# A graph network's set-up reordered, with node degrees counted by one broadcast comparison and halving additions

## The edit

- The degrees: for each group of windows, six comparisons with a sum each become, for two groups at once, one comparison of the broadcast rows with six constants, four additions that halve the row from 384 to 24 and one reduction.
- The first two tiles' edges are loaded in the set-up block, before the small tables are stored and before the degrees come back; the tables are stored before the degrees.
- On VectorE the search for chunks comes ahead of building the first half of the keys and the minimum; the degrees come ahead of the feed-forward weights.
- The parameter loads move from ScalarE's queue to GpSimd's.
- The set-up's product uses two PSUM buffers; the turned feed-forward weights share a bank with the turned x, after the product's loop.
- The high halves of `h_split` are made 13 after tile 0 and then 4 after each window group of tile 1; the low halves follow tile 1's one-hots on VectorE. `dinv` is made at the start of GpSimd's pipeline.

```diff
@@ shared between the blocks
+        ev = sb(gnn, "ev", [P, 2, WPT, WC, 2])
+        def load_edges_sp(sp, k, u):
+            load_edges(sp, mybir.EngineType.SP, ev_loaded, k, u, range(0, 8))
+            load_edges(sp, mybir.EngineType.SP, ev_loaded, k, u, range(8, SP_WINDOWS))
+
+        def load_edges_pool(pool, k, u):
+            load_edges(pool, mybir.EngineType.Pool, ev_loaded_pool, k, u, range(SP_WINDOWS, WPT))
...
@@ set-up, PSUM
-            wt_ps = ps(ph, "wt_ps", [P, KC, D])
-            h_ps = ps(ph, "s_h_ps", [P, 512])
+            h_ps = [ps(ph, f"s_h_ps{i}", [P, 512]) for i in range(2)]
+            wt_ps = xt_ps[:, :].rearrange("p (c d) -> p c d", c=KC)
...
@@ set-up, SyncE
                     sp.dma_start(starts[:, :], start_tab.rearrange("(a w) -> a w", a=1)).then_inc(start_loaded, 16)
-
-                    sp.wait_ge(near, WG * (WIN + 1))
-                    sp.dma_start(deg_tab.rearrange("t (h e) -> (t h) e", h=2),
-                                 degs_w[:, :, :].rearrange("p g d -> p (g d)")).then_inc(deg_stored, 16)
-                    sp.wait_ge(deg_stored, 16)
-                    sp.dma_start(degs_n[:, :], deg_tab[:, :]).then_inc(deg_loaded, 16)
+                    sp.wait_ge(keys_stored, 16)
+                    sp.wait_ge(start_loaded, 16)
+                    for k in range(2):
+                        load_edges_sp(sp, k, k)
                     sp.dma_start(src_tab.rearrange("(b p) e -> p b e", p=P), src_f[:, :, :]).then_inc(tabs_stored, 16)
                     with nc.allow_non_contiguous_dma(reason="two small tables"):
                         sp.wait_ge(minmax_done, 2)
                         sp.dma_start(most_tab.rearrange("b p -> p b"), tmax[:, :]).then_inc(tabs_stored, 16)
                         sp.dma_start(least_tab.rearrange("b p -> p b"), tmin[:, :]).then_inc(tabs_stored, 16)
-                    sp.wait_ge(start_loaded, 16)
-                    sp.wait_ge(keys_stored, 16)
+
+                    sp.wait_ge(near, -(-WG // 2) * NEAR)
+                    sp.dma_start(deg_tab.rearrange("t (h e) -> (t h) e", h=2),
+                                 degs_w[:, :, :].rearrange("p g d -> p (g d)")).then_inc(deg_stored, 16)
+                    sp.wait_ge(deg_stored, 16)
+                    sp.dma_start(degs_n[:, :], deg_tab[:, :]).then_inc(deg_loaded, 16)
                     sp.wait_ge(tabs_stored, 48)
...
@@ set-up, GpSimd
+                    for i in range(L):
+                        if i > 0:
+                            pool.dma_start(w_gnn[:, i, :, :],
+                                           gnn_w[i, :, :].rearrange("(k p) d -> p k d", p=P)).then_inc(params_loaded, 16)
+                        for j, v in enumerate((gnn_b, gnn_gamma, gnn_beta)):
+                            pool.dma_start(rows3[:, i, j, :],
+                                           v[i:i + 1, :].partition_broadcast(P)).then_inc(params_loaded, 16)
...
                     for w in range(WG):
                         g.indirect_dma_start(got_row(w), None, dst_tab[0:CH - 2, :, :].rearrange("c k e -> c (k e)"),
                                              bass.IndirectOffsetOnAxis(idx[:, w:w + 1], 0)).then_inc(rows_got, 16)
+                    pool.wait_ge(keys_stored, 16)
+                    pool.wait_ge(start_loaded, 16)
+                    for k in range(2):
+                        load_edges_pool(pool, k, k)
                     roots(pool, rstd_x, mv_x, stat_steps, 0)
...
@@ set-up, TensorE
-                        if t >= 1:
-                            pe.wait_ge(raw_made, t)
+                        if t >= 2:
+                            pe.wait_ge(raw_made, t - 1)
...
-                        if t == 24:
+                        if t == 30:
                             pe.wait_ge(bound, L)
                             nc.tensor.matmul(wsum_ps, ones_f[:, :], wsum[:, :], start=True, stop=True).then_inc(bound_pe, 1)
...
@@ set-up, VectorE
+                    dve.wait_ge(thr_loaded, 16)
+                    for g in range(WG):
+                        if g >= 1:
+                            dve.wait_ge(find, g)
+                        v.tensor_scalar(junk_s[0:WP, :], most_ps[0:WP, 0:CH], thr[:, g:g + 1], None, ALU.is_lt, ALU.add,
+                                        accum_out=whole[:, g:g + 1]).then_inc(find, 1)
+                    dve.wait_ge(find, WG)
+                    dve.wait_ge(key_done, 1)
+                    v.tensor_copy(idx[:, :], whole[:, :]).then_inc(idx_made, 1)
                     dve.wait_ge(part_done, 4)
                     v.scalar_tensor_tensor(keys[:, :, :, 0], dst_f[:, :, :], float(T), tile_f[:, :, :],
                                            ALU.mult, ALU.add).then_inc(key_done, 1)
...
+                    for d in range(WIN):
+                        v.memset(d_iota[:, d, :], float(d)).then_inc(near_set, 1)
+                    dve.wait_ge(near_set, WIN)
+                    dve.wait_ge(keys_stored, 16)
+
+                    for n, g in enumerate(range(0, WG, 2)):
+                        m = min(2, WG - g)
+                        step = [n * NEAR]
+
+                        def linked(ins):
+                            step[0] += 1
+                            ins.then_inc(near, 1)
+                            dve.wait_ge(near, step[0])
+                        for a in range(2):
+                            if a < m:
+                                linked(v.tensor_scalar(rel[:, a, :], got_row(g + a), thr[:, g + a:g + a + 1], 1000.0,
+                                                       ALU.subtract, ALU.min))
+                            else:
+                                linked(v.memset(hits[:, 1, :, :], 0.0))
+                        linked(v.tensor_tensor(hits[:, 0:m, :, :], rel[:, 0:m, :].unsqueeze(2).to_broadcast([WP, m, WIN, 3 * P]),
+                                               d_iota[:, :, :].unsqueeze(1).to_broadcast([WP, m, WIN, 3 * P]), ALU.is_equal))
+                        size = 3 * P
+                        while size > 24:
+                            size //= 2
+                            linked(v.tensor_tensor(hits[:, 0:m, :, 0:size], hits[:, 0:m, :, 0:size],
+                                                   hits[:, 0:m, :, size:2 * size], ALU.add))
+                        linked(v.tensor_reduce(degs_w[:, g:g + m, :], hits[:, 0:m, :, 0:size], AX.X, ALU.add))
...
-                    for g in range(WG):
-                        if g >= 2:
-                            dve.wait_ge(near, (g - 1) * (WIN + 1))
-                        v.tensor_scalar(rel[:, g % 2, :], got_row(g), thr[:, g:g + 1], 1000.0, ALU.subtract, ALU.min).then_inc(near, 1)
-                        dve.wait_ge(near, g * (WIN + 1) + 1)
-                        for d in range(WIN):
-                            if d >= 1 or g >= 1:
-                                dve.wait_ge(near, g * (WIN + 1) + 1 + d)
-                            v.tensor_scalar(hit[:, :], rel[:, g % 2, :], float(d), None, ALU.is_equal, ALU.add,
-                                            accum_out=degs_w[:, g, d:d + 1]).then_inc(near, 1)
...
@@ pipeline, GpSimd
-                        if isinstance(k, int) and k == 1:
-                            pool.wait_ge(degs_seen, 1)
-                            g.tensor_tensor(dinv[:, :], deg1[:, :], neg_half[:, :], ALU.pow).then_inc(dinv_ready, 1)
...
                     g.memset(counts_sum[:, :], 0.0).then_inc(counts_kept, 1)
+                    pool.wait_ge(deg1_ready, 1)
+                    g.tensor_tensor(dinv[:, :], deg1[:, :], neg_half[:, :], ALU.pow).then_inc(dinv_ready, 1)
...
@@ pipeline, VectorE
                             v.tensor_tensor(scale_x[:, :], scale_up[:, 0, :], rstd_x[:, :], ALU.mult).then_inc(scales_made, 1)
+                        if isinstance(k, int) and k == 1:
                             for s in range(T):
                                 dve.wait_ge(hi_made, s + 1)
                                 v.scalar_tensor_tensor(h_split[:, s, D:2 * D], state[:, s, :], scale_x[:, s:s + 1],
...
@@ pipeline, ScalarE
+                            if isinstance(k, int) and k == 1:
+                                high_parts(AHEAD + g * 4, min(AHEAD + (g + 1) * 4, T))
                         if isinstance(k, int) and k == 0:
                             act.wait_ge(scales_made, L + 1)
-                            for s in range(T):
-                                nc.scalar.activation(h_split[:, s, 0:D], state[:, s, :], ACT.Copy,
-                                                     scale=scale_x[:, s:s + 1]).then_inc(hi_made, 1)
+                            high_parts(0, AHEAD)
```

More of the change, by code:

```diff
@@ L146, in build_gnn_ffn @@
             sem(s) for s in ("thr_loaded", "find", "idx_made", "rows_got", "start_stored", "start_loaded", "rest_found"))
-        near, deg_stored, deg_loaded, deg_turned, deg1_ready = (
-            sem(s) for s in ("near", "deg_stored", "deg_loaded", "deg_turned", "deg1_ready"))
```

(95 more changed lines are left out.)

## The computation

```python
def gnn(x, W, b, gamma, beta, row, col):     # self loops are appended to row and col
    deg  = segment_sum(ones, col)            # the node degrees
    norm = rsqrt(deg)[row] * rsqrt(deg)[col]
    for i in range(3):
        h = x @ W[i]
        h = segment_sum(h[row] * norm[:, None], col) + b[i]
        x = relu(_ln(h) * gamma[i] + beta[i])
    return x

def ffn(h, ln_w, ln_b, W, b):
    for _ in range(30):
        h = h + 0.01 * tanh(h)
        h = h * sigmoid(h)
        h = (_ln(h) * ln_w + ln_b) @ W.T + b
    return h

x = x + gnn(_ln(x), ...)
x = x + ffn(_ln(x), ...)
```

## Baseline

| | before |
|---|---|
| median of 3 runs | 3827.68 us (3825.99 to 3828.07) |
| profiled execution, its own time | 3824.65 us |
| its span in the profile | 3823.0 us |
| TensorE busy | 3636.1 us, 95% |
| VectorE busy | 2403.0 us, 63% |
| ScalarE busy | 1687.5 us, 44% |
| GpSimd busy | 1658.3 us, 43% |
| mean granted TensorE clock | 0.981 of full speed |

### Profiler output for the unedited kernel

The page is one execution under the profiler, slowest core; times in us unless marked ns, Lnnn a source line. Parts: engine busy times, 40 slices in busy tenths (PEclk is TensorE's granted clock), DMA queues, the critical chain, the costliest instruction groups (busy, mean ns, idle before and its releaser), DMA issues. The chain is left out here.

```text
span 3823.0 us, 68163 instructions
## 1 busy us (share of the span) xinstructions
PE 3636.1 (95%) x19110; PEld 2463.2 (64%) x19111; DVE 2403.0 (63%) x7268; ACT 1687.5 (44%) x3026; POOL 1658.3 (43%) x1398
## 2 busy tenths in 40 slices
PE   5389999999979999999999989999999999999999
PEld 4245555555544444444444468888888888888888
DVE  8587777777712222225555567777777777777776
ACT  2355555555511111110000066666666666666665
POOL 3233333333200000001111167777777777777776
PEclk8799999999989999999999999999999999999999
DMA  5122232232233333335555320000000000000002
GB/s 171 12 88 87 86 103 87 86 103 88 85 152 135 136 142 142 135 126 176 177 178 178 137 71 0 0 0 0 0 0 0 0 0 0 0 0 0 0 0 67
DMA packets 186459, 281.83 MB, mean 74 GB/s; under 512 B 122037, under 2 KB 167279, under 8 KB 167588
## 3 DMA queue, kind: packets, MB, share of 16 engines
q1 hardware_dynamic: 140788, 178.41, 14.4%
q10 hardware_dynamic: 32368, 100.29, 6.9%
q0 software_dynamic: 13248, 2.49, 0.7%
HBM read 184.44 MB, written 96.66 MB: 74 GB/s over the span
## 5 line engine op out<-in xcount | busy, mean ns | idle before, releaser
L1707 PE MATMUL h_ps<-w_scan,zt 128*128 128x256 f32 x5880 | 1407.6, 379 | 0.0
L1707 PEld LDWEIGHTS h_ps<-w_scan,zt 128*128 128x128 f32 x5880 | 1052.0, 190 | 108.4
L1638 DVE SCALAR_TENSOR_TENSOR state<-h_ps,zrs,b_up 128x256 f32 (+1 forms) x1421 | 621.2, 472 | 390.1 <-PE h_ps L1707 389.7
L1673 POOL TENSOR_TENSOR h<-h,state 128x1792 f32<-128x1792 f32 x210 | 839.0, 3996 | 2.6 <-ACT h L1604 2.6
L786 PE MATMUL f_acc<-h_split,strip 128*128 128x512 f16 x2401 | 588.8, 379 | 0.3 <-POOL strip L651 0.3
L857 ACT ACTIVATE strip<-win_ps 128x588 f16<-128x588 f32 (+1 forms) x539 | 343.3, 638 | 469.4 <-PE win_ps L774 469.3
L1617 ACT ACTIVATE z<-h 128x1792 f32<-128x1792 f32 x210 | 356.7, 1698 | 417.1 <-POOL h L1673 417.1
L1363 PE MATMUL acc<-state,strips 128*128 128x512 f16 x2401 | 527.4, 380 | 13.0 <-DMA strips<-count_tab 13.0
L1363 PE MATMUL acc<-h_split,strips 128*128 128x512 f16 x2401 | 520.1, 380 | 6.6 <-DMA strips<-count_tab 5.5
L1653 DVE BATCH_NORM_STATS2 zst<-z 128x6 f32<-128x256 f32 x1470 | 498.5, 410 | 7.9 <-ACT z L1617 7.9
L1425 ACT ACTIVATE low<-acc 128x256 f32<-128x256 f32 x98 | 37.5, 383 | 998.3 <-PE acc L1363 998.3
(11 more groups left out here) (183 smaller groups left out, 2535.5 us busy)
## 6 DMA issues: line engine op xcount, KB each, us to landing
strips<-count_tab SPq DMA_DIRECT2D x98, 1568.0 KB, 6.6
count_tab<-strip ACTq DMA_DIRECT2D x49, 1568.0 KB, 5.6
ev<-key_tab SPq DMA_DIRECT2D x686, 2.0 KB, 1.8
ev<-key_tab POOLq DMA_DIRECT2D x392, 2.0 KB, 4.5
resid_tab<-yb ACTq DMA_DIRECT2D x49, 128.0 KB, 6.5
resid<-resid_tab SPq DMA_DIRECT2D x1, 6272.0 KB, 21.1
x_in<-in_x_dram ACTq DMA_DIRECT2D x48, 128.0 KB, 6.8
xs<-in_x_dram ACTq DMA_DIRECT2D x6, 896.0 KB, 13.2
```

The lines of the kernel that those rows point to most:

```text
L1638: last = v.scalar_tensor_tensor(scan_h[:, bass.ds((sh % G) * TS + i, 1), :].rearrange("p a d -> p (a d)"), h_ps[j][:, a * D:(a + 1) * D], ...
L1673: nc.gpsimd.tensor_tensor(h2[:, u, :, :], h2[:, u, :, :], scan_h[:, bass.ds((k % G) * TS, TS), :], ALU.add).then_inc(h2_done, 1)
L1707: last = nc.tensor.matmul(h_ps[j][:, a * D:(a + 1) * D], zt[:, u, 4 * j + 2 * a + c, :], w_scan[:, c, :], start=c == 0, stop=c == KC - 1)
```

## Measured

Faster: a run takes 1.3% less time than it did.

The changed kernel takes 3778.27 us (median of four runs, 3776.66 to 3779.76), the kernel before 3826.84 us in the same comparison: 48.6 us less, a ratio of 0.9873 with the 95% interval [0.9856, 0.989]. It is faster by more than 0.2%, and inside the forecast range. The profiled execution itself took 3776.89 us, with a span of 3775.2 us against 3823.0.

What follows compares the result with a forecast made beforehand. TensorE bounds the first-layer pipeline from 224.22 us on, behind a serial set-up; 44 us saved to the first hot_src, plus the low halves' reordering less a 4 us wait, sum to about 55: 3772 us, range 3760 to 3787.

Steps and rivals of the forecast that it cites:

- The edges: Before the first one-hots on VectorE: 11.9 us of waiting for the first edge loads vanish.
- The halves: First tiles: low halves (19.6 us) run behind tile 1's one-hots while TensorE accumulates tile 0, then waits some 4 us.
- The earlier start of the degrees: Set-up on VectorE: about 7 us saved by earlier indices and no wait for TensorE's weight sum.
- the size of the new count of the degrees: Degree counting on VectorE: 6.6 us per group pair, about 37 for eleven groups, about 1 for constants; 6 saved of 43.9.
- what follows the degrees: Set-up end: only the degree round trip remains; degrees end near 114, next block begins near 120, 32 us earlier.
- nothing would be given back later: Pipeline after the set-up and first tiles: nothing later gives back the sum of about 55 us.
- The way to the other side: GpSimd's 21 parameter loads take several us each, delaying the gathers by over 55 us: about 3835 us; chance of slower 0.02.

## Afterwards

### Why the prediction was right, and where it was off

The prediction was 3772 us, 55 us less than before; 48.6 us were measured. Direction and mechanism held: a serial set-up stood ahead of a pipeline that TensorE fills to the end, so what the set-up no longer waits for comes off the time. TensorE began the third tile's windows 49.5 us earlier (174.68 instead of 224.22), and the span is 47.8 us shorter. The order of the set-up and of the first tiles made this, and two of the sizes in the sum were wrong, both on the side of too much gain.

**The main cause is the new order, not the new count.** The largest part is the small tables. Two of 6.5 KB, whose elements go one by one to scattered places, follow an 832 KB store in the queue; that one landed 4.4 us after its issue, at 132.9 us, and the second small one at 151.8, 18.9 us later. All three were issued after the degrees, and the next block waited for them until 152.44. Put back there alone, the three stores made the changed kernel 16.3 us slower (3794.58 us); moved ahead alone, in the kernel before, they took off 19.3 us (3802.57 against 3821.84). The Trainium skill says in "DMA: Bandwidth & Descriptors", section "Rules for kernel authors", that a last dimension that is not contiguous becomes one descriptor per element, and that a transfer is to be issued early and awaited late. The trace agrees: 3495 packets of under 512 B between 126 and 154 us of the kernel before, about the 3328 elements of the two tables, and the same stores cost nothing once they lie beside the count: issued by 93 us, the last landed at 112.2, ahead of the degrees' end at 119.0.

**The edges.** The prediction took off the 11.9 us that VectorE waited for the first edges. With the edges loaded in the next block again the wait was 10.0 us and the kernel 10.8 us slower (3789.11 us). This step held.

**The halves.** It let TensorE start on the first tile's sum while VectorE still made the low halves, with a wait of some 4 us for the third tile's one-hots afterwards. The low halves are the second f16 part of the scaled rows, which VectorE makes in 19.5 us. The wait was 4.58 us. From the first one-hots to the third tile passed 47.0 us instead of 59.0; with all halves made first again the kernel was 10.5 us slower (3788.76 us). This step held.

**The earlier start of the degrees.** It was put at 7 us, for earlier indices of the gathers and for no wait for a weight sum of TensorE. It is 6.6 (82.86 to 76.25, the start of the constants), but that the number came out is in part luck. The indices were ready 2.9 us earlier, yet the gathers started at 45.22 us instead of 44.21, as GpSimd waited for the stores of the destination table, and VectorE began on the gathered rows only 0.35 us earlier (61.03 against 61.38). Of the two long operations that were to move behind the search for chunks one did, 1.9 us; the minimum stood behind it already. The wait for the weight sum, 4.1 us, went as forecast. The remaining 2.1 us are feed-forward weights on VectorE that moved behind the degrees and have to be paid there.

TensorE reached the weight sum at 67.13 us instead of 80.27 for two reasons; by an estimate from the two traces either alone would have brought it ahead of VectorE's asking at 76 us. The product starts 6.8 us earlier (32.78 against 39.57): ScalarE, which copies for it, spent 24.58 to 37.8 us issuing parameter loads in the kernel before, and these went to GpSimd's queue. And on two PSUM buffers it takes 1.09 us a tile instead of 1.67. With one buffer put back VectorE waited 8.5 us at this place, and the kernel took 6.4 us more (3784.62 us); that is more than the 4.1 us of the kernel before, as the sum now stands six tiles later in the product. No run moved the parameter loads alone.

**The step that failed is the size of the new count of the degrees.** It was to take about 38 us with its constants, 6 less than the old 43.9; it takes 42.7, 1.1 less. With the old count put back in the new order the kernel was 1.7 us slower (3779.92 us), and the third tile 1.65 us later. The comparison came out as forecast, 2.56 us for two groups. The rest did not: the four additions took 2.99 us instead of 2.5, since each carries about 0.16 us that does not halve with its elements (1357 ns for 2304 elements, 758 ns for 1152), and with it a pair of groups took 7.0 us instead of 6.6; the odd last group took 5.4 us instead of the 3.3 of half a pair, 1.02 of it to fill the second half of its buffer; the constants take 2.25 us instead of 1. The additions cost more than the comparison they serve. The kernel before had one operation in two sizes that shows such a fixed part (count, busy us, mean ns):

```profile
L714 DVE TENSOR_TENSOR hot_key<-iota_g,key_rel 128x2352 f16<-128x2352 f16 x20 | 27.1, 1403 | 4.3 <-PE win_ps L774 4.3
L714 DVE TENSOR_TENSOR hot_key<-iota_g,key_rel 128x1176 f16<-128x1176 f16 x3 | 2.3, 761 | 0.2 <-PE win_ps L774 0.2
```

Half the elements take 0.64 us off, so some 0.12 us stay, and the four additions come to 2.8 us by these two rows, an estimate. The Trainium skill has this in "VectorE: DVE Perf Modes", section "The TRN2 errata — SBUF-src ops pay a fixed extra latency per instruction", which names a measured fixed term of about 150 cycles, for a copy, at 0.96 GHz: an estimate of 0.156 us. The trace agrees, with 0.16 us.

**The second miss is smaller: what follows the degrees.** About 6 us were allowed from their end to the next block; it takes 7.8. The prediction counted only the degrees' way through memory. But the feed-forward weights had moved behind the degrees, and their products on TensorE stand ahead of turning the degrees. TensorE had been busy for 0.28 us of the 32 us from 88 to 120, and its granted clock from 120 to 126 us was 0.57 of full speed, near the lower level of 1.2 GHz. The two sets of four products took 2.07 and 1.91 us there, 1.03 each before, where the clock was 1.00, and VectorE waited 3.04 us for them. With the weights ahead of the degrees, as in the kernel before with the three stores moved alone, the same stretch took 4.1 us (127.28 to 131.33). So the move of the feed-forward weights took 2.1 us away ahead of the degrees and, by these two traces, some 3.7 more passed behind them; no run has it undone alone. The lines of TensorE's timeline in the changed kernel:

```profile
120.92 2.07 PE L429 MATMUL bias_ps<-w_raw,lnb_wide 128*128 128x256 f32 x4 [32.63 <-DVE w_scaled L552]
122.79 1.91 PE L431 MATMUL bias_ps<-w_scaled,mean_mat 128*128 128x256 f32 x4
124.63 0.34 PE L435 MATMUL most_ps<-ident,degs_n 49*128 49x49 f32 x1
```

**Little was given back.** That nothing would be given back later was nearly so: the third tile itself takes 18.9 us on TensorE (174.68 to 193.56) instead of 17.0 (224.22 to 241.25). The 4.58 us of waiting are followed by a granted clock of 0.52 until 180 us, against 1.00 in the first 5.6 us of that tile before. After that the lead is 47.7 to 48.1 us through the first layer, and 47.8 at the last products (3760.94 against 3808.69).

The 49.5 us at the third tile are 7.8 to the end of the degrees, 17.9 from there to the next block, 11.8 of edges and 12.0 of halves. The runs that put one part back do not add up to this: each is measured beside the other changes, and their medians come from different rounds, in which the kernel before differed by up to 5 us.

**The way to the other side did not come.** The prediction feared that GpSimd's 21 parameter loads would take several us each and delay the gathers by over 55 us. They took GpSimd from 9.5 to 25.3 us, 0.75 us each, when it had nothing else to do until 45.2.

### What to carry to other kernels

Look at what the end of a serial block waits for last: two stores of 6.5 KB with scattered elements took 18.9 us here behind one of 832 KB that took 4.4, and they cost nothing once they were issued before the long computation beside them. A tree of halving operations paid a fixed 0.16 us or so at each level here, so price such a tree from two measured sizes of the same operation and not by the rate of the largest: here six comparisons with a sum cost nearly the same as one wide comparison and its tree. When work is moved behind a long stretch in which TensorE idles, count its products at the lower clock (2.07 us instead of 1.03 here). And a part that is put back alone is sized beside the other changes: one PSUM buffer brought a wait of 8.5 us where the kernel before had 4.1.

### What the hardware showed that was not expected

- The second of two scattered 6.5 KB stores to memory landed 21.6 to 21.8 us after its issue in both kernels, and 18.9 us (kernel before) after the 832 KB store ahead of both, which took 4.4.
- TensorE's granted clock was 0.52 of full speed, near its lower level of 1.2 GHz, in the 5.4 us behind an idle time of only 4.58 us, although the stretch from 158 to 170 us ahead of it ran at 1.00. The rows of the windows view (stretch, length, busy time of TensorE, weight load, VectorE, ScalarE and GpSimd, granted clock, DMA share, GB/s):

```profile
158.00:170.00 12.00, 11.93 (x57) 5.06 (x55) 11.97 (x33) 11.63 (x34) 0.00 (x0) 1.00 0.08 35
170.00:174.60 4.60, 0.10 (x1) 0.00 (x0) 4.57 (x5) 0.00 (x0) 1.89 (x4) 0.82 0.12 5
174.60:180.00 5.40, 5.28 (x18) 2.37 (x19) 5.40 (x4) 2.53 (x7) 4.16 (x7) 0.52 0.19 7
```
